# Output products of a short-key attention: four heads at a time, with exponentials written in place

### What does this kernel compute?

```python
h_q = (x @ w_q.T).reshape(b, lq, H, DH)
h_k = (key_value_states @ w_k.T).reshape(b, lk, H, DH)
h_v = (key_value_states @ w_v.T).reshape(b, lk, H, DH)
score = jnp.einsum('bqhd,bkhd->bhqk', h_q, h_k)
score = score + position_bias[None]
m = attention_mask[:, None]
score = jnp.where(m, score, -jnp.inf)
score = jax.nn.softmax(score, axis=-1)
score = jnp.where(m, score, 0.0)
attn = jnp.einsum('bhqk,bkhd->bqhd', score, h_v).reshape(b, lq, H * DH)
out = attn @ w_out.T
return hidden_states + out
```

### What was edited?

In the few-key branch the four transposes of a group of heads (4g to 4g+3) are issued together, once its last head's probabilities are there, into the four quarters of one bank; ScalarE copies the bank, and two steps after the group's last head the sixteen output products of the group follow together. The results of `outer` are kept for four heads (four tiles instead of two). The exponentials and the probabilities are written over the scores, in a ring of six tiles, so the two tiles of probabilities go. To make room, the bias of a group has one buffer instead of two, and the mask words and the mask of the few keys lie in a tile that later holds query weights, so the first load of these waits for the mask. The semaphores that count transposes and output products are raised by three ahead of the loop and by four per group, and ScalarE's copies of the transposed probabilities stay one per step.

```diff
+SCORES = GH + 2
-        u_sb = two("u_sb", [P, D])
+        u_sb = [sb(f"u_sb{i}", [P, D]) for i in range(GH)]
-        score = [sb(f"score{i}", [P, HB, P]) for i in range(GH)]
-        prob = two("prob", [P, HB, P])
+        score = [sb(f"score{i}", [P, HB, P]) for i in range(SCORES)]
-        bias_sb = two("bias_sb", [P, GH * P])
+        bias_sb = sb("bias_sb", [P, GH * P])
-        mask_words = sb("mask_words", [P, BATCH, SEQ // 4], U32)
+        mask_words = wqi[0][:, 0:BATCH * SEQ // 4].bitcast(U32).rearrange("p (b k) -> p b k", b=BATCH)
...
             def load_bias(g):
-                if g >= 2:
-                    sp.wait_ge(score_mm, (g - 1) * GH)
-                sp.dma_start(bias_sb[g % 2][:], bias[head_of(g * GH) // GH]).then_inc(bias_dma[g % 2], 16)
+                if g >= 1:
+                    sp.wait_ge(score_mm, g * GH)
+                    sp.wait_ge(bias_dma, 16 * g)
+                sp.dma_start(bias_sb[:], bias[head_of(g * GH) // GH]).then_inc(bias_dma, 16)
...
                 if n >= WO_RING:
+                    sp.wait_ge(u_mm, n - WO_RING + 1)
                     sp.wait_ge(out_used, n - WO_RING + 1)
...
             load_k(0)
+            sp.wait_ge(mask_ok, GH + 1)
             load_q(0)
...
                 def turn(n):
+                    if few and n % GH < GH - 1:
+                        return
                     pe.wait_ge(prob_ok, n + 1)
                     pe.wait_ge(v_ok, n + 1)
                     pe.wait_ge(kept_v_ok, shared_count(n))
                     if few:
-                        j = n % GH
-                        mm = pe.transpose(bank[3][:, 0:P], prob[n % 2][:].rearrange("p b k -> p (b k)")[:, j:N:GH], ident)
+                        for j in range(GH):
+                            whole = score[(n - n % GH + j) % SCORES][:].rearrange("p b k -> p (b k)")
+                            mm = pe.transpose(bank[3][:, j * P:(j + 1) * P], whole[:, j:N:GH], ident)
...
-                    mm.then_inc(turned_mm, 1)
+                    mm.then_inc(turned_mm, GH if few else 1)
...
+                def weigh_group(n):
+                    first = n - n % GH
+                    part = {0: 2, BLOCK: 3, 3 * BLOCK: 4}.get(first)
+                    pe.wait_ge(turned_ok, n + 1)
+                    pe.wait_ge(u_ok, n + 1)
+                    for j in range(GH):
+                        begins, ends = part is not None and j == 0, first + j + 1 in ATTENDED.values()
+                        for b in range(HB):
+                            if begins:
+                                pe.wait_ge(acc_read, (part - 1) * TT + b + 1)
+                            rows = slice(b * FEW, (b + 1) * FEW)
+                            mm = pe.matmul(acc[b][:], prob_t[n % 2][rows, j * P:(j + 1) * P], u_sb[j][rows, :], start=begins,
+                                           stop=ends, skip_group_check=True)
+                            if ends and b < HB - 1:
+                                mm.then_inc(acc_full, 1)
+                    mm.then_inc(out_used, GH)
...
                 def weigh(n):
+                    if few:
+                        if n % GH == GH - 1:
+                            weigh_group(n)
+                        return
...
+                if few:
+                    pe.sem_inc(turned_mm, GH - 1)
+                    pe.sem_inc(out_used, GH - 1)
                 for n in range(-LEAD_K, HN + 1):
...
             def exponentials(n):
                 act.wait_ge(shifted_ok, n + 1)
-                if n >= 2:
-                    act.wait_ge(turned_mm, n - 1)
-                act.activation(prob[n % 2][:], score[n % GH][:], ACT.Exp).then_inc(exp_ok, 1)
+                act.activation(score[n % SCORES][:], score[n % SCORES][:], ACT.Exp).then_inc(exp_ok, 1)
...
             def copy_outer(n):
                 act.wait_ge(u_mm, n + 1)
-                if n >= 2:
-                    act.wait_ge(out_used, n - 1)
-                act.activation(u_sb[n % 2][:], bank[1][:], ACT.Copy).then_inc(u_ok, 1)
+                if n >= GH:
+                    act.wait_ge(out_used, n - n % GH)
+                act.activation(u_sb[n % GH][:], bank[1][:], ACT.Copy).then_inc(u_ok, 1)
...
             def add_mask(n):
-                if n >= GH:
-                    dve.wait_ge(exp_ok, n - GH + 1)
+                if n >= SCORES:
+                    dve.wait_ge(turned_mm, (n - SCORES) // GH * GH + GH)
```

More of the change, by code:

```diff
@@ L177, in decoder_kernel @@
         v_sb = two("v_sb", [P, N])
-        score = [sb(f"score{i}", [P, HB, P]) for i in range(GH)]
-        prob = two("prob", [P, HB, P])
+        score = [sb(f"score{i}", [P, HB, P]) for i in range(SCORES)]
         prob_t = two("prob_t", [P, N])
-        bias_sb = two("bias_sb", [P, GH * P])
-        piece_raw = [prob_t[0][:], prob_t[1][:], prob[0][:].rearrange("p b k -> p (b k)"), prob[1][:].rearrange("p b k -> p (b k)"),
+        bias_sb = sb("bias_sb", [P, GH * P])
+        piece_raw = [prob_t[0][:], prob_t[1][:], score[GH][:].rearrange("p b k -> p (b k)"),
+                     score[GH + 1][:].rearrange("p b k -> p (b k)"),
                      v_sb[0][:], v_sb[1][:]]
         piece = [raw.bitcast(I32) for raw in piece_raw]
-        mask_words = sb("mask_words", [P, BATCH, SEQ // 4], U32)
-        mask_u8 = mask_words[:].bitcast(U8)
+        mask_words = wqi[0][:, 0:BATCH * SEQ // 4].bitcast(U32).rearrange("p (b k) -> p b k", b=BATCH)
+        mask_u8 = mask_words.bitcast(U8)
         mask_add = [sb(f"mask_add{j}", [P, BATCH, P], BF16) for j in range(GH)]
-        few_add, key_scale = sb("few_add", [P, BATCH, FEW]), sb("key_scale", [P, 2])
+        few_add = wqi[0][:, BATCH * SEQ // 4:].rearrange("p (b k) -> p b k", b=BATCH)
+        key_scale = sb("key_scale", [P, 2])
         row_valid = sb("row_valid", [P, BATCH])
@@ L227, in decoder_kernel @@
         kept_k_ok, kept_v_ok = sem("kept_k_ok"), sem("kept_v_ok")
-        bias_dma = [sem("bias_dma0"), sem("bias_dma1")]
+        bias_dma = sem("bias_dma")
         const_dma, mask_dma, resid_dma, out_dma = sem("const_dma"), sem("mask_dma"), sem("resid_dma"), sem("out_dma")
@@ L384, in _ @@
                 load_v(n)
-                load_bias(n)
+            load_bias(0)
             load_o(0)
@@ L405, in _ @@
                     load_a(A30, A30 % 2, w3[0][:, 0:2 * D])
-                if n % GH == 1 and 2 <= n // GH + 2 < HALVES * GROUPS:
-                    load_bias(n // GH + 2)
+                if n % GH == 1 and 0 <= n // GH and n // GH + 1 < HALVES * GROUPS:
+                    load_bias(n // GH + 1)
                 if n == LOAD_30:
@@ L505, in _ @@
             load_stage(1, xT[1])
-            pool.dma_start(mask_words[:], mask).then_inc(mask_dma, 16)
+            pool.dma_start(mask_words, mask).then_inc(mask_dma, 16)
             pool.dma_start(ad_sb[:], ad).then_inc(mask_dma, 16)
@@ L753, in add_bias @@
                     else:
-                        pe.wait_ge(bias_dma[g % 2], 16 * (g // 2 + 1))
-                        rows = bias_sb[g % 2][:].rearrange("p (h k) -> p h k", h=GH)
+                        pe.wait_ge(bias_dma, 16 * (g + 1))
+                        rows = bias_sb[:].rearrange("p (h k) -> p h k", h=GH)
                         rows = rows[:, j, :].unsqueeze(1).broadcast_to([P, HB, SEQ])
@@ L797, in turn @@
                     if few:
-                        j = n % GH
-                        mm = pe.transpose(bank[3][:, 0:P], prob[n % 2][:].rearrange("p b k -> p (b k)")[:, j:N:GH], ident)
+                        for j in range(GH):
+                            whole = score[(n - n % GH + j) % SCORES][:].rearrange("p b k -> p (b k)")
+                            mm = pe.transpose(bank[3][:, j * P:(j + 1) * P], whole[:, j:N:GH], ident)
                     else:
                         for b in range(HB):
-                            mm = pe.transpose(bank[3][:, b * P:(b + 1) * P], prob[n % 2][:, b, :], ident)
-                    mm.then_inc(turned_mm, 1)
+                            mm = pe.transpose(bank[3][:, b * P:(b + 1) * P], score[n % SCORES][:, b, :], ident)
+                    mm.then_inc(turned_mm, GH if few else 1)
                 def values(n):
@@ L854, in outer, with weigh @@
                     mm.then_inc(u_mm, 1)
-                def weigh(n):
-                    part = {0: 2, BLOCK: 3, 3 * BLOCK: 4}.get(n)
-                    par, slot, begins, ends = n % 2, n % WO_RING, part is not None, n + 1 in ATTENDED.values()
+                def weigh_group(n):
+                    first = n - n % GH
+                    part = {0: 2, BLOCK: 3, 3 * BLOCK: 4}.get(first)
                     pe.wait_ge(turned_ok, n + 1)
                     pe.wait_ge(u_ok, n + 1)
-                    if not few:
-                        pe.wait_ge(wo_dma[slot], 16 * (n // WO_RING + 1))
+                    for j in range(GH):
[9 more added lines that the diff above has]
+                    mm.then_inc(out_used, GH)
+                def weigh(n):
+                    if few:
```

(28 more changed lines are left out.)

### What does the profiler show before the change?

The page is one execution under the profiler, slowest core; times in us unless marked ns, Lnnn a source line. Parts: engine busy times, 40 slices in busy tenths (PEclk is TensorE's granted clock), DMA queues, the critical chain, the costliest instruction groups (busy, mean ns, idle before and its releaser), DMA issues.

```text
span 730.8 us, 12317 instructions
## 1 busy us (share of the span) xinstructions
PE 707.6 (97%) x4074; PEld 553.0 (76%) x4074; DVE 523.0 (72%) x848; ACT 408.5 (56%) x747; POOL 95.3 (13%) x88
## 2 busy tenths in 40 slices
PE   8999999999999999999999999999999999999993
PEld 6788887888888988777667777877766548888882
DVE  6657779668646676766987786676699978678765
ACT  6343233323436666766776776666677774455542
POOL 2000000047000900000000000000004002303703
PEclk9999999999999999999999999999999999999998
DMA  7456652355455756577898875667799524433541
GB/s 280 174 190 240 204 185 81 97 185 174 160 212 165 247 187 200 186 227 234 301 325 282 260 247 196 204 204 229 233 302 299 193 89 143 155 130 130 180 150 60
DMA packets 70681, 145.10 MB, mean 199 GB/s; under 512 B 7920, under 2 KB 8192, under 8 KB 69984
## 3 DMA queue, kind: packets, MB, share of 16 engines
q1 hardware_dynamic: 69200, 137.26, 57.0%
q0 software_dynamic: 1200, 6.70, 2.4%
q10 hardware_dynamic: 224, 0.39, 0.2%
HBM read 142.23 MB, written 2.10 MB: 197 GB/s over the span
## 4 chain that ended last, share of the span: by engine, by line
PE 89%; DVE 3%; DMA 3%; ACT 2%; issue 1%; POOL 1%; SPq 0%; ACTq 0%; DVEq 0%; POOLq 0%
PE bank L561 38%; PE acc L561 16%; PE acc L870 9%; PE bank L772 8%; PE bank L848 8%; PE bank L737 7%; PE bank L594 1%; PE bank L799 1%; PE bank L750 1%; DMA a_raw<-a 1%; DMA b_raw<-b 1%; DMA wv<-wvh 1%; POOL resid L534 1%; DVE a_lo L1329 0%; DVE mask_add L1566 0%
## 5 line engine op out<-in xcount | busy, mean ns | idle before, releaser
L1329 DVE TENSOR_TENSOR a_lo<-a_raw,a_hi 128x1024 fp32r<-128x1024 f32 (+3 forms) x47 | 57.8, 1231 | 78.2 <-ACT a_hi L1040 68.1
L561 PE MATMUL bank<-feat_hi,a_hi 128*128 128x512 f32 x260 | 101.9, 392 | 1.2 <-DVE a_lo L1329 1.0
L561 PE MATMUL bank<-feat_lo,a_hi 128*128 128x512 f32 x260 | 101.2, 389 | 0.0
L561 PE MATMUL acc<-b_hi,tile_hi 128*128 128x512 f32 x224 | 87.5, 391 | 1.4 <-DVE tile_lo L1329 1.4
L561 PE MATMUL acc<-b_hi,tile_lo 128*128 128x512 f32 x224 | 87.2, 389 | 0.0
L870 PE MATMUL acc<-u_sb,prob_t 32*128 32x512 f32 x512 | 73.1, 639 | 1.1 <-ACT u_sb L1233 1.1
L1057 ACT ACTIVATE tile_hi<-pair 128x512 fp32r<-128x512 f32 x54 | 33.9, 629 | 67.8 <-DVE pair L1391 37.8
L772 PEld LDWEIGHTS bank<-t_ring,xn 128*128 128x128 f32 x512 | 62.1, 192 | 8.5 <-issue 7.2
L561 PE MATMUL bank<-feat_hi,a_lo 128*128 128x512 f32 x172 | 67.0, 389 | 0.0
L1200 ACT ACTIVATE t_ring<-bank 128x512 f32<-128x512 f32 x64 | 38.2, 597 | 51.3 <-PE bank L737 50.9
L461 POOL TENSOR_SCALAR scale<-moments 128x4 f32<-128x4 f32 (+1 forms) x9 | 2.6, 285 | 482.9 <-DVEq L1452 482.6
(11 more groups left out here) (159 smaller groups left out, 1653.1 us busy)
## 6 DMA issues: line engine op xcount, KB each, us to landing
wq<-wqn SPq DMA_DIRECT2D x64, 256.0 KB, 3.2
wqi<-ax SPq DMA_DIRECT2D x64, 256.0 KB, 3.8
wv<-wvh SPq DMA_DIRECT2D x64, 256.0 KB, 4.1
wo<-bx SPq DMA_DIRECT2D x64, 256.0 KB, 4.2
a_raw<-w SPq DMA_DIRECT2D x22, 512.0 KB, 3.7
wk<-ax SPq DMA_DIRECT2D x43, 256.0 KB, 3.9
a_raw<-a SPq DMA_DIRECT2D x21, 512.0 KB, 5.0
b_raw<-b SPq DMA_DIRECT2D x34, 256.0 KB, 2.6
```

Of the source, the lines that this page charges most:

```text
L561: mm = pe.matmul(out_ap, w, x, start=start and k == 0, stop=stop and k == len(products) - 1, skip_group_check=True)
L1329: return dve.tensor_tensor(out_ap, whole, high, ALU.subtract)
```

### What were the times without the change?

| | |
|---|---|
| time, median of 3 runs | 732.91 us (732.51 to 733.83) |
| the profiled execution's own time | 732.61 us |
| its span | 730.8 us |
| granted TensorE clock, mean share of full speed | 0.996 |
| TensorE busy (matmul) | 707.6 us, 97% |
| VectorE busy | 523.0 us, 72% |
| ScalarE busy | 408.5 us, 56% |
| GpSimd busy | 95.3 us, 13% |

### What was predicted before the run?

TensorE was taken to bound the attention stage; 1.3 us saved a group less 0.5 us for stalls, over 10 of 16 groups, gives 8 us and so 725 us, range 714 to 735.

### Faster or slower?

Change in run time: +1.4%.

The kernel with the change takes 743.45 us (742.56 to 744.2), the kernel before 732.81 us in the same rounds: ratio 1.0144, interval 1.0132 to 1.0157. It is slower by 10.6 us.

What follows compares the result with a forecast made beforehand.

Steps and rivals of the forecast that it cites:

- TensorE as the limit: Attention stage: TensorE, busy 39.83 of 40 us, sets the pace; 10 of 16 groups gain 0.8 us each, 8 us.
- The saving of the grouping: Output products and transposes issued in fours: filling and draining paid once, 1.0 us plus about 0.3 us saved a group.
- The stalls: Uneven head lengths, with ScalarE unable to run far ahead: 0.5 us lost a group in 10 groups.
- The stretches without keys and values: Some 6 groups where VectorE is busy 19.25 of 20 us and DMA 93 to 97%: nothing can go faster.
- The side conditions: Waiting on the six-tile score ring or the single bias buffer costs nothing, both being freed an iteration ahead.
- The counter-argument: Short heads, ScalarE- and VectorE-paced, give back nothing; the long head stalls both, 0.5 us per group: 741 us, chance 0.18.

### Why was the prediction wrong?

The forecast was 725 us, faster; measured were 743.45 us, against 732.81 before: slower by 10.6 us.

A step is one pass of the attention's loop over n. In the kernel after, one step of four holds the sixteen output products of a group (the long step), and the other three hold none (the short steps).

**The main cause.** In the steps that compute values but no keys, a head's output products ran in a time in which TensorE waits anyhow, for ScalarE to copy first the query products (0.60 us) and then the bank of the transposed probabilities (0.59 us), which the values are to overwrite. Moved into one step of four, the products left that wait empty: a short step took 4.65 us where it had taken 4.64 with the products, with TensorE idle for 1.22 us in it, and the long step grew from 7.37 to 9.49 us. Over the 14 steps of this kind the loss is 8.47 us, part of it for the products of two more heads than they held before. The copy itself was without use in three steps of four. With these copies and the wait for them left out, and everything else of the change kept, the kernel took 733.18 us, 10 us less than with them. With all of the change kept except the grouping (transposes and products of one head per step, but the ring of six tiles, the single bias buffer and the wait for the mask), it took 733.26 us, a ratio of 0.9999 to before (0.9989 to 1.001): the grouping is the whole loss. Without the empty copies the grouping still brought no gain over the kernel before, and the rest of the reason lies in the other steps. Four steps with keys and values (33 to 36) became shorter, 26.82 us against 28.02, but four with values only (10 to 13) still took 23.10 against 22.81, and four with keys only (26 to 29) 24.63 against 22.56.

**TensorE as the limit: the step that failed.** The prediction took TensorE's 39.83 us busy of 40 as proof that a microsecond of it less is a microsecond less of the loop, and put that to 10 of 16 groups. It holds in the 17 steps with keys and values, where other products fill the wait. It is false of the 21 steps with keys or values alone: there a chain from TensorE to ScalarE and back sets the length, and TensorE was busy only because the output products lay in it. With the output products of 48 of 64 heads left out of the kernel before, its time fell by 17 us, 0.36 us for a head, where 1.18 us was the length of them. Each head left out gave 1.15 us in steps with keys and values (33 to 36), nothing in steps with values only (10 to 13, 22.81 and 22.82 us), and 0.11 us in steps with keys only (26 to 29). The trace of the kernel before held the sign: in a step of values only (step 11), the output products ended at 324.38 and the copy of the transposed probabilities at 324.32, and the values began at 324.42. Two things ended within 0.06 us, and taking one away leaves the other.

The Trainium skill's page "Perfetto Trace Analysis", section "Identifying the Most-Contended Engine", says that the busy share of matmuls is "not a good measure of how close you are to roofline" (the highest rate that the hardware allows), and points to the share of weight loads, beside the share of peak arithmetic. The warning fits this case: TensorE was busy for 16.78 of 17 us from 315 to 332 of the kernel before, where a wait set the length. The share of weight loads separates the two kinds of steps only weakly here: it was 31.49 of 40 us (79%) from 280 to 320, where TensorE mostly sets the length, and 12.58 of 17 (74%) from 315 to 332.

**The saving of the grouping.** The prediction estimated 1.0 us a group for filling and draining between heads, 16 us in all, and 0.3 us for the transposes. The products' busy time fell by 13.7 us (73.1 to 59.4), and where TensorE was the limit four steps in a row (33 to 36) became 1.18 us shorter, 28.02 to 26.84, against the 1.3 us estimated. In steps 5 to 8, the last of which also transposes features, it was 0.59 us, 29.16 to 28.57. The size of this term was about right. One reading in it was not: the 0.21 us taken for the drain of a transpose are the whole distance from its start to the start of the output products. The 0.3 us still came out: where the transposes stood in fours and the products followed directly (401.58 to 402.16 with the products spread again), four took 0.58 us instead of 4 x 0.21 = 0.84.

The Trainium skill's page "TensorE: Matmul & The Clock Gate", section "Why this matters for your kernels", gives a speed-up of 3.07 for four products of 32 rows on separate row groups, and says that a single such product takes the time of a full-height one, which no run here shows. By the 0.85 us of a full-height product (499.60 to 500.45 in the kernel before), four in 1.14 us are an estimated 2.98 times as fast as one after the other, and sixteen in 3.71 us 3.67 times; the first agrees with the page.

**The stalls.** The prediction set 0.5 us a group for the uneven steps, because ScalarE can't run far ahead, and so a net gain of 0.8 us a group. Measured was a net loss in both kinds with a wait: 2.25 us in four steps with values only (10 to 13, 22.81 to 25.06; 1.48 in 42 to 45) and 2.11 us in four with keys only (26 to 29, 22.56 to 24.67). Set against the saving of 1.3 us that the prediction had estimated, that is 2.8 to 3.6 us a group and not 0.5 (an estimate). The mechanism there is the wait for a bank to be copied: with keys only, TensorE stood idle for 1.01 us before the product of values and output weights, until the copy of the keys had left its bank. That this second wait costs the 2.11 us is read from the timeline and was not tested by itself. ScalarE was not short of time, it was busy for 11.18 of 17 us in the worst stretch; it got its input late, since it waits for the query products in turn.

**The stretches without keys and values.** The prediction took them as limited by VectorE and DMA, with no gain. There was none: four such steps took 17.50 us instead of 16.65 (18 to 21) and 17.50 instead of 17.41 (50 to 53). Two of four steps became 1.2 to 1.4 us shorter, the third mostly longer by 1.05 (3.14 to 4.19 us in four of six cases), with TensorE waiting for ScalarE and ScalarE 0.71 us for VectorE, and the long step by 2.3. The copy that TensorE waits for in the third is that of the keys' bank, and it carries nothing new, since no keys are computed there.

**The side conditions.** That the score ring and the single bias buffer cost nothing was right, as the kernel with all of the change but the grouping shows (733.26 us, ratio 0.9999 to before).

**The counter-argument.** The strongest way to the other side was given as 741 us: short steps that give nothing back, a long step that stalls the rest. The time was near by luck in part: that short steps give nothing back was true of the steps with keys or values alone, but there the pace was set by the copies that TensorE waits for and not by busy ScalarE and VectorE.

What is left open: the kernel with spread products and transposes in fours, and no empty copies, took 727.52 us (ratio 0.9923 to before). How much of its 5.7 us below the kernel with the products in fours and no empty copies is the placement, and how much the loads of the output weights, which wait for less in it, was not separated.

### What carries over to other kernels?

Before moving or merging work of the engine that looks saturated, look at what the next instruction behind that work waits for besides it. Here ScalarE's copy ended within 0.06 us of the output products, so the products were free where they stood and cost time where they went. Judge that for each kind of step of a loop, since leaving out a head's products was worth 1.15 us in one kind of step here and nothing in another. And when a producer is grouped, group its consumer too: ScalarE's copies that ran on with nothing new to copy kept a bank locked, and with them gone the kernel took 733.18 us instead of 743.45.
